# Eighteen multiplications of zeros on the matrix engine ahead of the first input of an attention and experts kernel

### What is the reference?

```python
def reference(x, Wq, Wk, Wv, centroids, gamma, beta, W1, b1, W2, b2):   # x: (8, 512, 256) f32
    def attn(x):                             # 16 heads of 16
        q, k, v = ((x @ W.T).reshape(8, 512, 16, 16) for W in (Wq, Wk, Wv))
        q, k = rope(q), rope(k)              # the angle depends on the batch index alone
        weights = softmax(einsum('bqhd,bkhd->bhqk', q, k) / sqrt(16))
        return einsum('bhqk,bkhd->bqhd', weights, v).reshape(8, 512, 256)
    def ffn(x):                              # W1: (8, 1024, 256), W2: (8, 256, 1024)
        feats = x.reshape(-1, 256)
        expert = argmax(feats @ centroids.T, axis=1)
        alpha = sigmoid(sum(feats * centroids[expert], -1))
        y = feats + relu((layernorm(feats) * gamma[expert] + beta[expert]) @ W1[expert].T
                         + b1[expert]) @ W2[expert].T + b2[expert]
        return (alpha * y + (1 - alpha) * feats).reshape(x.shape)
    x = x + layernorm(attn(layernorm(x)))
    return x + layernorm(ffn(layernorm(x)))
```

### What was edited?

GpSimd's first work is now a fill of 128x512 bf16 zeros, in a part of the buffer `rest` that nothing has used yet. TensorE waits for the five fills alone, multiplies that tile with 32 of its own columns eighteen times into the three score banks, and only then waits for the constants and the normalised rows. Nothing reads the products: the first real score overwrites them. ScalarE's first wait counts one fill more.

```diff
+WARM = 18
...
-FILLS = 4
+FILLS = 5
...
+        idle_rows = rest[:, 0, 0:SEQ // 2].bitcast(BF16)
...
         @block.tensor
         def _(pe):
+            pe.wait_ge(s_fill, FILLS)
+            for i in range(WARM):
+                nc.tensor.matmul(score_bank[i % 3][0:32, :], idle_rows[:, 0:32], idle_rows, start=True, stop=True)
             pe.wait_ge(s_const, 16 * LOADS)
-            pe.wait_ge(s_fill, FILLS)
             pe.wait_ge(s_normed, TILES)
...
         @block.scalar
         def _(act):
 
-            act.wait_ge(s_fill, 1)
+            act.wait_ge(s_fill, 2)
...
         @block.gpsimd
         def _(pool):
+            nc.gpsimd.memset(idle_rows, 0.0).then_inc(s_fill, 1)
             nc.gpsimd.memset(half_neg[:], -0.5).then_inc(s_fill, 1)
```

### Where does the old version spend its time?

The page is one execution under the profiler, slowest core; times in us unless marked ns, Lnnn a source line. Parts: engine busy times, 40 slices in busy tenths (PEclk is TensorE's granted clock), DMA queues, the critical chain, the costliest instruction groups (busy, mean ns, idle before and its releaser), DMA issues.

```text
span 896.9 us, 15354 instructions
## 1 busy us (share of the span) xinstructions
PE 811.7 (91%) x4714; PEld 468.7 (52%) x4715; DVE 586.5 (65%) x1483; ACT 495.2 (55%) x1141; POOL 340.9 (38%) x521
## 2 busy tenths in 40 slices
PE   4689999999999999999999984259999999999994
PEld 2233333433434334334334221149999999999993
DVE  1588878878788788788787833653555555555542
ACT  2237677777767767777776673214444444444441
POOL 1302214514515326136043051133555555555532
PEclk9669999999999999999999998559999999999997
DMA  3603224133222232232241263335665656666640
GB/s 90 146 26 89 54 66 125 65 85 90 95 72 71 96 90 54 95 104 63 67 125 65 106 256 140 122 131 200 210 213 216 212 215 225 219 228 218 218 134 0
DMA packets 62209, 114.25 MB, mean 127 GB/s; under 512 B 9727, under 2 KB 48387, under 8 KB 56003
## 3 DMA queue, kind: packets, MB, share of 16 engines
q1 hardware_dynamic: 55433, 97.57, 33.9%
q0 software_dynamic: 4992, 14.43, 4.4%
q10 hardware_dynamic: 1728, 1.57, 0.8%
HBM read 75.39 MB, written 13.50 MB: 99 GB/s over the span
## 4 chain that ended last, share of the span: by engine, by line
PE 84%; DVE 5%; ACT 5%; issue 2%; DMA 1%; POOL 1%; SPq 0%; ACTq 0%; POOLq 0%; DVEq 0%
PE value_bank L492 14%; PE score_bank L478 12%; PE score_bank L660 12%; PE keyed_bank L485 12%; PE value_bank L669 7%; PE keyed_bank L669 7%; PE misc L433 7%; PE keyed_bank L660 4%; PE misc L442 3%; ACT store L831 3%; DVE row_max L1000 2%; PE misc L452 2%; PE misc L428 1%; PE misc L649 1%; PE misc L457 1%
## 5 line engine op out<-in xcount | busy, mean ns | idle before, releaser
L1000 DVE TENSOR_REDUCE row_max<-score_bank 128x1 f32<-128x512 f32 x512 | 335.2, 680 | 85.1 <-PE score_bank L478 82.0
L831 ACT ACTIVATE store<-keyed_bank 128x512 f32<-128x512 f32 x512 | 293.0, 599 | 152.5 <-PE keyed_bank L485 149.8
L478 PE MATMUL score_bank<-store 96*128 96x512 bf16 x512 | 202.5, 398 | 10.0 <-DMA store<-parts 8.4
L485 PE MATMUL keyed_bank<-store 99*128 99x512 bf16 x512 | 195.0, 383 | 7.3 <-ACT store L831 5.7
L880 ACT ACTIVATE rows<-score_bank,values 128x128 f32<-128x128 f32 x236 | 67.3, 368 | 146.7 <-PE score_bank L660 146.7
L478 PEld LDWEIGHTS score_bank<-store 96*128 96x128 bf16 x512 | 50.1, 98 | 165.4 <-DVE row_max L1000 120.0
L492 PE MATMUL value_bank<-store,values 128*32 128x512 f32 x1024 | 135.8, 604 | 0.1
L660 PEld LDWEIGHTS score_bank<-attn,store 128*128 128x128 f32 x944 | 113.1, 194 | 1.9
L660 PE MATMUL score_bank<-attn,store 128*128 128x128 f32 x944 | 113.2, 277 | 0.0
L485 PEld LDWEIGHTS keyed_bank<-store 99*128 99x128 bf16 x512 | 49.6, 98 | 95.0 <-ACT store L831 67.6
L1285 POOL TENSOR_TENSOR parts<-rest,parts 128x512 bf16<-128x512 f32 x32 | 37.0, 1156 | 110.3 <-ACT parts L795 109.2
(11 more groups left out here) (127 smaller groups left out, 921.4 us busy)
## 6 DMA issues: line engine op xcount, KB each, us to landing
store<-w1t SPq DMA_DIRECT2D x39, 1024.0 KB, 4.8
store<-parts SPq DMA_DIRECT2D x180, 128.0 KB, 2.4
rows_dram<-rows SPq DMA_DIRECT2D x8, 1024.0 KB, 4.5
store<-w2t SPq DMA_DIRECT2D x8, 1024.0 KB, 6.7
values<-pack SPq DMA_DIRECT2D x39, 134.0 KB, 2.1
x_in<-x SPq DMA_DIRECT2D x8, 512.0 KB, 3.5
x_res<-x SPq DMA_DIRECT2D x8, 512.0 KB, 3.5
store<-parts ACTq DMA_DIRECT2D x12, 128.0 KB, 3.8
```

The costliest lines, as they stand in the source:

```text
L478: nc.tensor.matmul(score_bank[bank][:], QS[0:STACK, par, head, t * P:(t + 1) * P], KS[0:STACK, par, head, :], start=True, stop=True).then_ ...
L485: nc.tensor.matmul(keyed_bank[i % 2][:], KS[0:FULL, par, head, t * P:(t + 1) * P], QS[0:FULL, par, head, :], start=True, stop=True).then_i ...
L831: nc.scalar.activation(probs[:, g % 2, j, c, :], keyed_bank[i % 2][:], ACT.Exp).then_inc(s_exp, 1)
L1000: nc.vector.reduce_max(row_max[:, k, i:i + 1], score_bank[score_place(i)[0]][:], AX).then_inc(s_rowmax, 1)
```

### What were the times without the change?

| | before |
|---|---|
| median of the timed runs | 897.73 us |
| profiled execution, its own time | 899.44 us |
| profiled execution, span | 896.9 us |
| PE busy | 811.7 us (91%) |
| DVE busy | 586.5 us (65%) |
| ACT busy | 495.2 us (55%) |
| chain that ended last, by engine | PE 84%, DVE 5%, ACT 5%, issue 2%, DMA 1% |

### What did the forecast say?

The prediction put TensorE on the path in the prologue: 3.0 us from the projections and 0.6 us from the transposes save 3.6 us, so 897.7 - 3.6 = 894.1 us, range 892.6 to 896.8 us.

### What happened to the run time?

Run time stayed within half a per cent, down by 0.39%.

The kernel with the change takes 894.27 us (median of 11 runs, 892.75 to 895.62), the kernel before 897.88 us (median of 11 runs, 895.75 to 900.18). The ratio is 0.9961, with a 95% interval of 0.9953 to 0.997: 3.6 us or 0.4% faster.

A forecast was written before the change was run, and what follows sets the result against it.

The forecast's parts named there:

- The path: Prologue: TensorE's transposes and projections lead through the splitting of the keys to the DMA landing at 36.1 us, releasing the first scores.
- The start of the zeros: Kernel start: eighteen products begin near 3.2 us, 0.43 us each, 7.7 us in all, through by 10.9 us, delaying nothing.
- The transposes: Prologue: the eight transposes lose about half of 1.97 us, of which some 0.6 us reaches the first projection.
- The projections: Prologue: seven of the sixteen passes of the projections drop from 0.86 to 0.43 us, 3.0 us less.
- the splitting keeps pace with the faster jobs: Prologue: the splitting of the keys keeps up with faster projections, and the DMAs start earlier by the same amount.
- The half clock of the scores: After the 8 us pause behind the projections: scores start at half speed as before, where VectorE bounds them.
- The pause before the real work: Between the last zeros product and 11.29 us: a short pause should not lose the clock, which earlier fell after about 2 us.
- the way to a slower kernel: Before 11.29 us: clock falls again, later fills delay the last constant 0.3 us; 898.0 us; slower by over 0.2% given 0.03.

### Why was the prediction right?

**The main cause is TensorE's clock in the prologue.** With the eighteen products of zeros taken out, and the rest of the change left in, the kernel took 898.07 us, as the kernel before (897.88 us). With them it took 894.27 us. TensorE comes to its first real work having just been busy for 6.83 us, and runs it at 2.4 GHz (weight loads of the projections 0.43 us apart); without the products it runs the first 8 us of it at 1.2 GHz (0.86 us apart).

**Where the time came from, step by step.** Two traces that both start the real work at 10.7 us, one without the products and one with them, give this sum:

| step | without | with | less by |
|---|---|---|---|
| first transpose to first projection | 10.73 to 13.36 us | 10.75 to 12.62 us | 0.76 us |
| projections | 9.86 us | 7.42 us | 2.44 us |
| last copy of the values by ScalarE to the first score | 26.89 to 34.87 us | 23.76 to 31.06 us | 0.68 us |
| first score to first product of the loop | 34.87 to 55.98 us | 31.06 to 52.17 us | 0.00 us |
| that product to the end of the span | 839.7 us | 840.2 us | -0.5 us |

The value projections between them last equally long to within 0.1 us. Together this is the 3.3 us between the spans of the two executions (895.7 and 892.4 us); the timed medians differ by 3.8 us.

**The path.** The prediction led from TensorE's prologue through the splitting of the keys to the DMA that releases the first scores. That the prologue leads there held: thirty-six products delayed the transposes by 2.8 us and the end by 2.6 us. The link in the middle was another one. ScalarE issues the twelve DMAs that stack the keys only after it has copied the values, and that copy waits for TensorE's value projections. The splitting was over just before: GpSimd's last two parts of it end at 21.35 + 2.27 = 23.62 us, and the copy starts at 23.76 us. In a timeline of the changed kernel the splitting is this line:

```profile
21.35 2.27 POOL L1289 TENSOR_TENSOR parts<-rest,parts 128x512 bf16<-128x512 f32 x2 [0.47 <-ACT parts L799]
```

The forecast did not suffer by it, because the value projections follow the others on TensorE and move forward with them. The same copy stands in the chain of the kernel before:

```profile
27.74 0.60 ACT values L802
```

These lines of the changed kernel's chain, 0 to 60 us (start, us, what), show the path that was moved forward:

```profile
12.62 3.70 PE misc L435 x8
...
16.33 3.70 PE misc L435 x8
20.03 3.70 PE misc L444 x16
23.74 0.02 issue
23.76 0.60 ACT values L806
...
27.10 3.91 DMA store<-parts
31.01 0.05 issue
31.06 0.62 PE score_bank L480
31.68 0.02 issue
31.70 8.47 DVE row_max L1004 x14
```

**The start of the zeros.** Forecast near 3.2 us and at 0.43 us each; they started at 3.26 us, 0.43 us apart. They were forecast to last 7.7 us, and took 6.83 us, since the last few ran at the higher clock. That was needed: zeros of 7.7 us would have ended at 11.0 us, still before the 11.29 us that the forecast took from the kernel before, but in this execution the last constant landed at 10.64 us already.

**The terms of the sum.** Two were sized a little wrong, in opposite directions, and one step failed. The transposes were to give 0.6 us and gave 0.8 us. The projections were to give 3.0 us, by halving seven passes. They gave 2.70 us against the trace of the kernel before, because the step "the splitting keeps pace with the faster jobs" did not hold. At 16.33 us TensorE waits for VectorE, which has to read a PSUM bank before the third job may overwrite it: it is idle for 0.84 us between weight loads, where an unhindered load follows after 0.24 us, and the one such wait in the kernel before was 0.61 us. Against the trace without products they gave 2.44 us: there the clock rose a quarter of a microsecond earlier within one pass (0.51 us between its loads instead of 0.76 us). The time forecast, 894.1 us, was met to within 0.2 us also because the DMA and clock terms of the table, +0.7 and -0.5 us, which the prediction did not have, nearly cancel. That part is luck.

**The half clock of the scores.** The prediction said that VectorE bounds the first scores, so that their half clock costs nothing. Ten more products ahead of the scores held the clock up until 36.8 us, 3.2 us into them. Fourteen row maxima took the same 8.47 us, scores followed each other every 0.60 us at either clock, and the kernel took 894.41 us. That step held.

**The pause before the real work.** The prediction took it that a short pause would not lose the clock. In the profiled execution of the changed kernel the pause was 0.66 us and the clock was kept. In the trace of the kernel with ten more products ahead of the scores, and the same eighteen in front, the pause was 2.77 us. The clock fell at about 12.9 us, between the transposes and the projections, which began at half speed, and 1.44 us of the gain went. The prediction had named this as the way to a slower kernel: a clock that rises early, zeros that run out, and a clock that falls again before the real work. It is real, but it takes back part of the gain only: the slowest of the 11 runs of the changed kernel took 895.62 us, less than the median before. In how many of those runs the clock fell is not known, as only one was profiled.

### What carries over to other kernels?

Where TensorE stands on the path after a wait, and equal instructions are twice as far apart at first as later, products that nobody reads can pay for the slow start, if they run up to the moment at which the real work can begin. Size them by both failures: nine ended 3.98 us too early, left the transposes at half speed and brought the time to 896.33 us, not clear of the 897.88 us before, and thirty-six came 2.8 us too late and cost 2.6 us, against 894.27 us for eighteen. In a pause whose next stage is bound by another engine they bring nothing, as the ten before the scores did.

### What did the runs show of the hardware?

**The moment at which the clock rises is not fixed.** The zeros start at 3.26 us in four traces, with the same instructions, and the spacing halves at about 6.2 us in two of them (nine products, and eighteen with ten more ahead of the scores), at about 8.3 us with thirty-six products and near 9 us in the changed kernel. The Trainium skill, "TensorE: Matmul & The Clock Gate", section "What's actually happening", says that the number of products that run at half speed varies from run to run of the same kernel; these traces agree.

**The same spread returns later in the kernel.** The clock falls in the pause after the projections in every trace but the one with products there, where it falls in the scores, and it is at half level in all six when the mixed work of the loop begins. There TensorE is the bound, and it takes a varying time until the clock rises. The table has it for the six traces, each start from the chain, each rise worked out from the granted clock of the 1 us window that holds it (0.65 in 56 to 57 us is a rise at 56.7 us):

| trace | first product of the loop | clock rises after it by | from it to the end of the span |
|---|---|---|---|
| nine products | 54.69 us | 2.6 us | 838.9 us |
| eighteen, and ten in the second pause | 54.52 us | 2.8 us | 839.0 us |
| before | 57.26 us | 3.6 us | 839.6 us |
| without products | 55.98 us | 3.8 us | 839.7 us |
| thirty-six products | 55.47 us | 3.9 us | 839.9 us |
| eighteen products | 52.17 us | 4.5 us | 840.2 us |

The later the rise, the longer the rest, in the same order in all six: 1.3 us between the ends. Two sums show where they lie. From the first product of the loop to L466, which multiplies rows with the experts' centroids late in the loop, it is 484.71 us with nine products (539.40 - 54.69) and 485.62 us with eighteen (537.79 - 52.17). That is 0.9 us more for a rise that came 1.9 us later, about what half speed costs. From the first product of the experts' slots to the end it is 296.4 us with nine and 296.9 us with eighteen, and there the clock rises a second time, 2.8 us and 3.8 us after that product. The timed runs spread more than that (892.75 to 895.62 us for the changed kernel), and a difference of 1 us between two single traces says little here. The window of the changed kernel with its rise:

```profile
56.00:57.00 1.00, 1.00 (x5) 0.36 (x3) 0.52 (x1) 0.12 (x1) 0.00 (x0) 0.65 0.00 0
```

Its columns are the stretch, its us, busy time and instructions of PE, PEld, DVE, ACT and POOL, granted clock, DMA share and GB/s.

**The stretch from the last copy to the first score varies too.** It took 8.4 us before, 8.0 us without products, 7.8, 7.7 and 7.6 us with thirty-six, eighteen and ten more, and nine products, and 7.3 us with eighteen. The DMAs move 227 to 236 GB/s in it in all six, so its length follows what is left to be moved when the copy starts: 8.40 us at 231 GB/s are 1.94 MB before, 7.30 us at 236 GB/s are 1.72 MB with eighteen. The windows of the stretch, before and with eighteen:

```profile
27.74:36.14 8.40, 0.00 (x0) 0.64 1.13 231
```

```profile
23.76:31.06 7.30, 0.00 (x1) 0.65 1.10 236
```

Why less is left was not tried, so the 0.7 us of this step in the sum above may be chance.
